# Two query units computed by rows in rounded parts and transposed afterwards, and feed-forward weights placed in the weight ring

## What was changed

Units q5 and q7 become split units: x by features is rounded and its remainder taken once (`xh`, `xl`), the units are multiplied with the rows as the stationary side, so that the result stands rows by features, ScalarE copies it to `q_rows`, and four transposes on TensorE write it back features by rows into the same bank, where `rope_products` reads it. The orders on TensorE, ScalarE and VectorE are changed around these units: output unit 0 now stands in two halves around the turning of q5, ahead of the scores of groups 3 and 4. The weights v1, u2 and v2 of the feed-forward no longer have memory of their own, but lie in ring slots 6, 7 and 0, so their loads wait until units o2, o3 and o4 have been split.

```diff
+BY_ROWS = [("q", _g) for _g in (5, 7)]
+SPLIT_UNITS = [u for u in UNITS if u[0] == "o" or u == ("v", 1) or u in BY_ROWS]
...
+        xh, xl = sb("xh", [P, EC, P], F32R), sb("xl", [P, EC, P], F32R)
+        q_rows = sb("q_rows", [P, 2, E])
...
-        v1 = sb("v1", [P, 2 * INTER])
-        u2 = sb("u2", [P, CH, RANK])
-        v2 = sb("v2", [P, E])
+        f0 = len(UNITS) % RAW
+        v1 = raw[:, f0:f0 + 2]...[:, 0:2 * INTER]
+        u2 = raw[:, f0 + 2]...[:, 0:CH * RANK]...
+        v2 = raw[:, f0 + 2]...[:, CH * RANK:CH * RANK + E]
...
             sp.dma_start(u1[:], t["u1"]).then_inc(u1_in, 16)
+            for n in range(2):
+                sp.wait_ge(*emptied(UNITS[len(UNITS) + n - RAW]))
             sp.dma_start(v1, t["v1"]).then_inc(v1_in, 16)
+            sp.wait_ge(*emptied(UNITS[len(UNITS) + 2 - RAW]))
             sp.dma_start(u2[:, 0:CH - 1, :], t["u2"]).then_inc(u2_in, 16)
...
+            def rows_high():                        # ScalarE
+                act.wait_ge(xT_ok, 1)
+                copy(xh[:], xT[:]).then_inc(xh_ok, 1)
+            def queries_by_rows(u):
+                n = BY_ROWS.index(u)
+                act.wait_ge(*multiplied(u))
+                copy(q_rows[:, n % 2], turn(u)).then_inc(rows_ok, 1)
...
             rows_by_features()
+            rows_high()
             context_high()
...
             exp(1)
             exp(2)
+            high(1)
             probs_by_keys(1)
-            high(2)
+            high(3)
             probs_by_keys(2)
-            high(2)
+            queries_by_rows(("q", 5))
+            high(4)
             exp(3)
             exp(4)
-            high(1)
             heads_high(1)
-            high(1)
             probs_by_keys(3)
             high(2)
             values(1)
             probs_by_keys(4)
             high(4)
+            heads_high(2)
             exp(5)
             exp(6)
-            heads_high(2)
+            queries_by_rows(("q", 7))
+            high(1)
             probs_by_keys(5)
+            high(1)
             probs_by_keys(6)
...
+                if u in BY_ROWS:                    # VectorE, rope_products
+                    dve.wait_ge(turned, BY_ROWS.index(u) + 1)
+                else:
+                    dve.wait_ge(*multiplied(u))
...
+            def rows_low():
+                dve.wait_ge(xh_ok, 1)
+                tt(xl[:], xT[:], xh[:].bitcast(F32), ALU.subtract).then_inc(xl_ok, 1)
...
             rope_products(("k", 1))
+            low(3)
+            rope_products(("q", 4))
+            low(1)
             rotate(("k", 1))
-            rope_products(("q", 4))
             rotate(("q", 4))
+            rope_products(("q", 5))
             low(2)
-            rope_products(("q", 5))
             masked(3)
             masked(4)
             low(1)
             normalise(3)
             low(1)
             normalise(4)
-            low(1)
             heads_low(1)
             rope_products(("q", 6))
-            low(1)
             rotate(("q", 5))
             rotate(("q", 6))
             low(4)
             masked(5)
             masked(6)
-            low(1)
+            heads_low(2)
             normalise(5)
             low(1)
             normalise(6)
-            heads_low(2)
             rope_products(("q", 7))
+            low(1)
             rotate(("q", 7))
             low(2)
             masked(7)
             low(1)
             heads_low(3)
             normalise(7)
-            low(3)
+            low(4)
             heads_low(4)
+            low(1)
...
+            def by_rows(u, a):                      # TensorE
+                if a == 0:
+                    pe.wait_ge(*vacated(u))
+                    if u == BY_ROWS[0]:
+                        pe.wait_ge(xl_ok, 1)
+                product(turn(u), u, xh, xl, (a, a + 1))
+            def turn_rows(u):
+                n = BY_ROWS.index(u)
+                pe.wait_ge(rows_ok, n + 1)
+                dst = turn(u).rearrange("p (b i h q) -> p i h b q", b=B, i=2, h=2)
+                for k in range(CHUNKS):
+                    ins = nc.tensor.transpose(dst[:, k // 2, k % 2], q_rows[:, n % 2, k * P:(k + 1) * P], ident[:])
+                ins.then_inc(turned, 1)
...
             project(("q", 4))
             transpose_probs(2)
-            project(("q", 5))
+            by_rows(("q", 5), 0)
+            by_rows(("q", 5), 2)
+            output(0, (0, 1))
+            turn_rows(("q", 5))
+            output(0, (2, 3))
             scores(SCORED[2])
             attend(1)
-            output_all(0)
             project(("q", 6))
             transpose_probs(3)
             second_values()                         # in two calls, same work
             transpose_probs(4)
             output_all(1)
             scores(SCORED[3])
             attend(2)
-            project(("q", 7))
+            for a in (0, 2):
+                by_rows(("q", 7), a)
             output(2, (0, 1))
+            turn_rows(("q", 7))
             transpose_probs(5)
             output(2, (2, 3))
             transpose_probs(6)
```

More of the change, by code:

```diff
@@ L47 @@
 SLICED = {"q": 3, "k": 1, "v": 1, "o": 0}
-SPLIT_UNITS = [u for u in UNITS if u[0] == "o" or u == ("v", 1)]
+BY_ROWS = [("q", _g) for _g in (5, 7)]
+SPLIT_UNITS = [u for u in UNITS if u[0] == "o" or u == ("v", 1) or u in BY_ROWS]
 NTH_SPLIT = {u: n for n, u in enumerate(SPLIT_UNITS)}
@@ L122, in xattn_ffn @@
         u1 = sb("u1", [P, EC, RANK])
-        v1 = sb("v1", [P, 2 * INTER])
-        u2 = sb("u2", [P, CH, RANK])
-        v2 = sb("v2", [P, E])
+        f0 = len(UNITS) % RAW
+        assert f0 + 3 <= RAW and 2 * INTER <= 2 * CHUNKS * E and CH * RANK + E <= CHUNKS * E
+        v1 = raw[:, f0:f0 + 2].rearrange("p n c e -> p (n c e)")[:, 0:2 * INTER]
+        u2 = raw[:, f0 + 2].rearrange("p c e -> p (c e)")[:, 0:CH * RANK].rearrange("p (c r) -> p c r", r=RANK)
+        v2 = raw[:, f0 + 2].rearrange("p c e -> p (c e)")[:, CH * RANK:CH * RANK + E]
         b1c, b1t = sb("b1c", [P, 2, CH - 1]), sb("b1t", [P, 2])
@@ L167, in xattn_ffn @@
         hi_ok, lo_ok, projected_ok, output_ok = (sem(n) for n in ("hi_ok", "lo_ok", "projected_ok", "output_ok"))
+        xh_ok, xl_ok, rows_ok, turned = (sem(n) for n in ("xh_ok", "xl_ok", "rows_ok", "turned"))
         rope_mul, rot_ok, v_ok = sem("rope_mul"), sem("rot_ok"), sem("v_ok")
@@ L258, in _ @@
             sp.dma_start(u1[:], t["u1"]).then_inc(u1_in, 16)
-            sp.dma_start(v1[:], t["v1"]).then_inc(v1_in, 16)
+            for n in range(2):
+                sp.wait_ge(*emptied(UNITS[len(UNITS) + n - RAW]))
+            sp.dma_start(v1, t["v1"]).then_inc(v1_in, 16)
+            sp.wait_ge(*emptied(UNITS[len(UNITS) + 2 - RAW]))
             sp.dma_start(u2[:, 0:CH - 1, :], t["u2"]).then_inc(u2_in, 16)
             sp.dma_start(u2[0:CL, CH - 1, :], t["u2_tail"]).then_inc(u2_in, 16)
-            sp.dma_start(v2[:], t["v2"]).then_inc(v2_in, 16)
+            sp.dma_start(v2, t["v2"]).then_inc(v2_in, 16)
             sp.dma_start(b1c[:], t["b1"]).then_inc(b1_in, 16)
@@ L342, in rows_by_features @@
                 copy(xT[:], TQ.rearrange("p (h q) -> p h q", h=GH)).then_inc(xT_ok, 1)
+            def rows_high():
[4 more added lines that the diff above has]
+                act.wait_ge(*multiplied(u))
+                if n >= 2:
+                    act.wait_ge(turned, n - 1)
+                copy(q_rows[:, n % 2], turn(u)).then_inc(rows_ok, 1)
             def context_high():
@@ L491, in rope_products @@
                 r, n = NTH_ROPE[u], int(u[0] == "q")
-                dve.wait_ge(*multiplied(u))
+                if u in BY_ROWS:
+                    dve.wait_ge(turned, BY_ROWS.index(u) + 1)
+                else:
+                    dve.wait_ge(*multiplied(u))
                 if r < 2:
@@ L552, in _ @@
             nc.vector.tensor_scalar(xn[:], x[:], mv[:, 0:1], scale[:], ALU.subtract, ALU.mult).then_inc(xn_ok, 1)
+            rows_low()
             widen_table()
@@ L715, in first_values, with second_values @@
                 ins.then_inc(projected_ok, 1)
-            def second_values():
+            def by_rows(u, a):
[11 more added lines that the diff above has]
+                ins.then_inc(turned, 1)
+            def second_values(a):
                 u = ("v", 1)
[L719 to L722, removed]
+                if a == 0:
+                    pe.wait_ge(cl_ok, 1)
+                    pe.wait_ge(*vacated(u))
+                product(turn(u), u, ch, cl, (a, a + 1))
             def scores(gs):
@@ L814, in _ @@
             transpose_probs(2)
-            project(("q", 5))
+            by_rows(("q", 5), 0)
[3 more added lines that the diff above has]
+            output(0, (2, 3))
             scores(SCORED[2])
             attend(1)
-            output_all(0)
             project(("q", 6))
             transpose_probs(3)
-            second_values()
+            second_values(0)
+            second_values(2)
             transpose_probs(4)
```

## What the kernel has to compute

```python
def attention(query, ctx, pos, mask):           # 16 x 64 rows of 512; H = 32 heads, KVH = 8, D = 128
    q = rope(heads(query @ Wq, 32), pos)        # Wq 512 x 4096
    k = rope(heads(ctx @ Wk, 8), pos)           # Wk, Wv 512 x 1024
    v = heads(ctx @ Wv, 8)
    k, v = repeat(k, 4), repeat(v, 4)
    scores = where(mask == 0, -1e9, einsum("bhqd,bhkd->bhqk", q, k) / sqrt(128))
    return merge(softmax(scores) @ v) @ Wo      # Wo 4096 x 512
def ffn(x):
    gate, up = split(x @ U1 @ V1 + b1)          # U1 512 x 128, V1 128 x 2752
    return silu(gate) * up @ U2 @ V2 + b2       # U2 1376 x 128, V2 128 x 512
x = x + attention(layernorm(x), ctx, pos, mask)
x = x + ffn(layernorm(x))
```

## The kernel as it stood

| | us |
|---|---|
| median of 3 runs | 105.64 (105.39 to 106.39) |
| profiled execution, time | 105.82 |
| profiled execution, span of its slowest core | 104.0 |
| spans of the 8 cores | 103.0 to 104.0 |
| TensorE busy | 98.2 (94% of the span) |
| VectorE busy | 68.7 (66%) |
| ScalarE busy | 50.1 (48%) |

### One profiled run, no edit

The page is one execution under the profiler, slowest core; times in us unless marked ns, Lnnn a source line. Parts: engine busy times, 40 slices in busy tenths (PEclk is TensorE's granted clock), DMA queues, the critical chain, the costliest instruction groups (busy, mean ns, idle before and its releaser), DMA issues.

```text
span 104.0 us, 2015 instructions; the slowest of 8 cores (103.0 to 104.0 us)
## 1 busy us (share of the span) xinstructions
PE 98.2 (94%) x779; PEld 88.1 (85%) x779; DVE 68.7 (66%) x129; ACT 50.1 (48%) x128; POOL 8.9 (9%) x13
## 2 busy tenths in 40 slices
PE   5999599999999999999999999999999999899980
PEld 5999496499999999999898879988787789699950
DVE  0134036735474966698999999996999824678421
ACT  5006403233000578152995886935797480467510
POOL 4040003000000000000000000001600430003100
PEclk9999999999999999999999999999999999999999
DMA  1999999999999999999999999999981000000002
GB/s 29 214 292 280 321 342 342 345 337 347 340 334 343 315 362 328 372 334 343 343 296 362 321 347 362 304 327 292 305 252 43 0 0 0 0 6 0 0 0 101
DMA packets 5736, 24.92 MB, mean 240 GB/s; under 512 B 880, under 2 KB 1360, under 8 KB 3680
## 3 DMA queue, kind: packets, MB, share of 16 engines
q1 hardware_dynamic: 5552, 24.61, 72.6%
q10 hardware_dynamic: 144, 0.13, 0.4%
q0 software_dynamic: 32, 0.07, 0.2%
HBM read 24.54 MB, written 0.26 MB: 238 GB/s over the span
## 4 chain that ended last, share of the span: by engine, by line
PE 80%; DMA 9%; DVE 5%; SPq 2%; issue 1%; ACT 1%; DVEq 0%
PE QB L676 31%; DMA raw<-wq_pieces_d 9%; PE SB L736 8%; PE YB L699 7%; PE YB L703 6%; PE YB L700 6%; PE OB L764 4%; PE OB L877 2%; DVE t L444 2%; PE QB L703 2%; PE QB L699 2%; PE QB L700 2%; PE QB L892 2%; PE TP L746 2%; SPq L251 2%; PE SB L895 1%
## 5 line engine op out<-in xcount | busy, mean ns | idle before, releaser
L676 PE MATMUL QB<-xT,raw 128*128 128x128 f32 x256 | 30.2, 276 | 1.3 <-DMA raw<-wq_pieces_d 1.3
L676 PEld LDWEIGHTS QB<-xT,raw 128*128 128x128 f32 x256 | 29.3, 192 | 1.7 <-issue 1.4
L444 DVE TENSOR_TENSOR wl<-raw,wh 128x1024 fp32r<-128x1024 f32 x18 | 21.7, 1233 | 1.1 <-ACT wh L304 1.1
L304 ACT ACTIVATE wh<-raw 128x1024 fp32r<-128x1024 f32 x18 | 18.1, 1050 | 3.7 <-DMA raw<-wv_d 2.2
L358 ACT ACTIVATE probs<-sm,rmax 128x64 f32<-128x64 f32 x32 | 10.7, 335 | 4.5 <-DVE rmax L533 4.5
L699 PE MATMUL YB<-wh,oh 128*128 128x512 f32 x28 | 11.8, 423 | 0.0
L700 PE MATMUL YB<-wh,ol 128*128 128x512 f32 x28 | 11.1, 396 | 0.0
L444 DVE TENSOR_TENSOR t<-QB,cos 128x512 f32<-128x512 f32 x9 | 6.2, 687 | 5.8 <-PE QB L676 5.7
L304 ACT ACTIVATE oh<-OB 128x1024 fp32r<-128x1024 f32 (+1 forms) x5 | 4.2, 844 | 10.7 <-PE OB L764 10.7
L736 PEld LDWEIGHTS SB<-kT,qT 64*128 64x128 f32 x128 | 7.5, 187 | 1.9 <-DVE qT L444 0.9
L703 PE MATMUL YB<-wl,oh 128*128 128x512 f32 x28 | 8.8, 395 | 0.0
(11 more groups left out here) (123 smaller groups left out, 135.0 us busy)
## 6 DMA issues: line engine op xcount, KB each, us to landing
raw<-wo_d SPq DMA_DIRECT2D x8, 1024.0 KB, 16.6
raw<-wq_d SPq DMA_DIRECT2D x5, 1024.0 KB, 21.9
raw<-wq_pieces_d SPq DMA_DIRECT2D x6, 512.0 KB, 12.7
v<-v_d SPq DMA_DIRECT2D x1, 1376.0 KB, 19.9
raw<-wk_pieces_d SPq DMA_DIRECT2D x4, 256.0 KB, 5.9
raw<-wv_pieces_d SPq DMA_DIRECT2D x2, 512.0 KB, 11.5
raw<-wk_d SPq DMA_DIRECT2D x1, 1024.0 KB, 19.2
raw<-wv_d SPq DMA_DIRECT2D x1, 1024.0 KB, 20.1
```

What stands on the lines that cost most here:

```text
L304: return nc.scalar.activation(dst, src, ACT.Copy)
L444: return nc.vector.tensor_tensor(o, a, b, op)
L676: return nc.tensor.matmul(dst[:, n // 2, n % 2], raw[:, slot(u), c, n * P:(n + 1) * P], src[:, c, :], start=start, stop=c == CHUNKS - 1, s ...
```

## On the chip

About level: a run takes 0.45% less time than it did.

| | before | after |
|---|---|---|
| median, us | 105.75 (22 runs) | 105.31 (22 runs) |
| ratio after / before | | 0.9955, 95% interval 0.9938 to 0.9971 |
| span of the slowest core in the profiled execution, us | 104.0 | 103.2 |

The change makes the kernel 0.45% faster, 0.48 us by the ratio (0.3 to 0.66), so within 1%. The ratio leaves out executions in which some cores showed a lower clock (two of the 22, 107.64 and 118.83 us), as in the experiments.

A forecast was written before the change was run, and what follows sets the result against it. TensorE was taken to bound the kernel where the change acts: 105.64 - 0.8 (less TensorE work) + 0.2 (waits) = 105.0 us, range 104.0 to 106.1; faster by over 1% 0.30, within 1% 0.52, slower by over 1% 0.18.

The forecast's parts named there:

- 0.8 us less work: TensorE at q5 and q7: 3.57 + 3.77 us in float32 minus 2 x (2.8 + 0.45) us by rows and turned back.
- The sum: TensorE, q5 and q7: each 12 products of 512 columns, about 2.8 us, plus four transposes, 0.45 us, replacing 3.57 and 3.77.
- net of 0.6 us forecast: Whole kernel: 0.8 us less TensorE work and 0.2 us of added waits, from 105.64 to 105.0 us.
- The wait ahead of the turning: TensorE at q7's turning: the copy stands behind two exponentials on ScalarE; wait up to 0.7 us, 0.2 us of waits likeliest.
- 4.6 us of new work: VectorE: four more pieces to subtract for q5 and q7, 1.16 us each.
- 4.2 us of idle time and slack: VectorE: 1.72 us idle before q4's rotary products, plus q7's rotation done 2.5 us before TensorE began its scores.
- The opposite case: VectorE 2.4 us behind from q7's pieces: late rotation, softmax of groups 5 and 6 holds transposes; waits about 1.5, 106.3 us.
- A step that missed: TensorE, scores of groups 3 and 4: start about when they did, half an output unit on either side of q5's turning.
- The feed-forward weights: Their loads now wait for slots; expected by about 82 us, not used before 91 us.

## Review

### Why the prediction was right, and where it was off

**The main cause.** The prediction took the kernel to be bound by TensorE and expected 0.8 us less work there, about 0.2 us of it given back in waits, 105.0 us. It went that way: with q5 and q7 made by rows the kernel came to 105.31 us from 105.75, a ratio of 0.9955 (0.9938 to 0.9971). The cause is the shorter row of TensorE at the two units: 32 float32 matmuls of 3.57 to 3.77 us are replaced by twelve products in rounded parts of 2.78 to 2.96 us and four transposes of 0.44 to 0.56 us that turn the result back. By the distances between fixed landmarks in TensorE's timeline, the stage with q5 went from 13.24 to 12.86 us and the stage with q7 from 7.96 to 7.70 us, and no other stage changed by more than 0.02 us. With only q5 by rows the first stage was short and the second as before, so the gains are separate and add up.

**The sum.** It took each product by rows at 2.8 us and each turning at 0.45 us. q5's product took 2.78 us and its turning 0.44 us. q7's product took 2.96 us, because it stands right behind the products with v, where a first matmul takes 0.43 us in place of 0.24. The 3.77 us of q7 in float32, at the same place, have that start-up in them (q5 and q6, elsewhere, took 3.57). It goes with the place and not with the unit: in the changed kernel q6 stands behind the products with v, and it takes 3.77 us. The prediction set a number with the start-up against one without: this is the term that was mis-sized, by 0.16 us. By the rows of the chain, what came off is 3.57 - 2.78 - 0.44 = 0.35 us and 3.77 - 2.96 - 0.56 = 0.25 us, 0.6 us in all, and by the stages 0.63. That the net of 0.6 us forecast agrees with this is in part luck: the 0.16 us too much at q7's product were made up for by a wait of 0.12 us where 0.2 was taken, and by some hundredths in the other terms. Of the way from 105.0 to 105.31 us, 0.11 us are a kernel before of 105.75 us over more executions, where the forecast began from 105.64; what is left lies within the noise of the start.

The Trainium skill, in "FP8 and Floating Point Precision", section "TensorE Precision Notes", has true float32 as four passes through the array, high and low parts of both sides. By that, at 2.4 GHz (the granted clock was 1.00 here), with one column in each cycle and one pass for a product in rounded parts, an estimate is 16 tiles x 128 columns x 4 / 2.4 = 3.41 us against 12 x 512 / 2.4 = 2.56 us; the traces have 3.57 and 2.78 us, so each lies about 0.2 us above that estimate and the difference of 0.8 us agrees.

Less than half of this difference at q5, 0.35 of 0.79 us, is left once the result is turned back.

**The wait ahead of the turning.** ScalarE's copy of q7 stood behind two exponentials, and up to 0.7 us of waiting was feared, 0.2 taken as likeliest. It was 0.12 us (the turning of q7 took 0.56 us and that of q5 0.44). ScalarE's order sets it: with about 2 us of VectorE's subtractions for q7 left out it stayed, and with the copy put ahead of the second exponential it went. That was no gain, as the later exponential made VectorE late for output unit 5, which cost 0.5 us.

**VectorE.** The prediction counted 4.6 us of new work against 4.2 us of idle time and slack, and held that this would do. It did: at q7 nothing of the gain was lost to VectorE, since with about 2 us of its subtractions there left out the median of every stage stayed the same. The opposite case, 106.3 us with VectorE behind, was 0.4 us away at that place: 2.3 us more work for VectorE made the stage 1.89 us longer. The Trainium skill, in "VectorE: DVE Perf Modes", section on the TRN2 errata, gives (N + 151) / 0.96 ns for a float32 addition of two tensors with N elements in each partition. Taken for the subtraction too, that is an estimate of 1224 ns for 1024 elements; the trace has 1.22 us for a single one. Four in a row take 4.63 us, 1.16 us each.

**A step that missed.** It said that the scores of groups 3 and 4 would start about when they did, with half an output unit on either side of the turning. Both halves stand ahead of the scores, which started 6.30 us behind the transposes of group 2, where it had been 3.89. This cost nothing, because what waits for these scores, the softmax of group 3, was ready by 53.8 us and TensorE wanted it at 54.8. That slack of 1 us was not in the prediction. When the copies and transposes of the two units were left out, it turned into a wait of TensorE on three cores, as the weights came late there: on one of them v1's landed at 48.27 us, and on another ScalarE could begin on those of output unit 1 only at 50.60 us, and the masks and exponentials of group 3 stand behind the pieces made of them.

**The feed-forward weights** were expected by about 82 us. The transfers were over by 80 us (the windows of the kernel after: core 2, TensorE's and the other engines' busy time, the clock, then the DMA share and GB/s):

```profile
78.00:80.00 2.00, 2.00 (x11) 1.59 (x10) 1.97 (x4) 1.54 (x2) 0.00 (x0) 1.00 0.22 72
80.00:84.00 4.00, 4.00 (x24) 3.02 (x23) 4.00 (x3) 2.51 (x5) 2.05 (x1) 1.00 0.00 0
```

They are first read at 90 to 91 us. With the feed-forward weights put into the ring of the kernel before and nothing else changed, all stages behind the first scores stayed as they were; the time had a ratio of 1.0033 (1.0002 to 1.0063), and whether the start is slower by that is open.

### What to carry to other kernels

Where an engine is busy without a gap, count the change in its own row of work, unit by unit, and take both sides of the difference from rows at the same place in the order: a first matmul behind another kind of work had 0.2 us in it that its neighbours had not. A fuller engine beside the bound cost nothing while it had slack, and beyond that nearly one to one; the busy share told neither, but adding a known piece of work did: 2.3 us more for VectorE cost 1.9 us, which leaves 0.4 us of room. When a gain is smaller than the noise of the start, compare distances between landmarks inside the trace: their medians over the cores repeated to 0.01 or 0.02 us where whole times differed by half a microsecond.

### What the runs showed that was not expected

The stages behind the first scores repeat on the 8 cores to some hundredths of a microsecond where nothing waits, from chip to chip too (from the scores of group 0 to the transposes of group 2 it is 22.07 us in all eight kernels), while the start varies from 18.9 to 20.8 us. Most of the spread of the times of these kernels is ahead of the first scores.

With the copies and transposes left out, 1.0 us less of TensorE's row, a wait on the weights' arrival of up to 0.6 us came up on three cores of eight. The weights were not far ahead of their use before that: from 40 to 52 us the transfer engines were busy 98% of the time in the changed kernel (344 GB/s), and on every one of its cores ScalarE had stood idle 0.5 to 1.4 us for the weights of output unit 1. Between a landing and its product lie the copy and the subtraction, and the softmax stands behind them in the same orders. That a faster stream of weights would give the full 1.0 us was not tested.
